# A graph-attention layer on one core: older groups ahead of the rounds, other round and tile sizes, shift steps in halves

### What does this kernel compute?

```python
x_t = x @ W2.T
er = (x * att_r).sum(-1)[dst]
el = ((concat([x[src], edge_attr]) @ W1.T) * att_l).sum(-1)
e = leaky_relu(er + el, 0.01)
alpha = exp(e - segment_max(e, dst)[dst]); alpha = alpha / segment_sum(alpha, dst)[dst]
out = segment_sum(x_t[src] * alpha[:, None], dst) + bias
out = layernorm(out) * ln_gamma + ln_beta
return layernorm(x + out)
```

### What was edited?

The sizes of the first tiles of the final stage, the last rounds, the place of the older group's work at a round, and the width of the shift steps' instructions are changed.

```diff
-    SIZES = (20, 32) + (TN,) * 13 + (28, 24)
+    SIZES = (12, 20, 28, 44) + (TN,) * 12 + (28, 24)
...
-    ROUNDS += [(KB - 1, b0, b1, lo) for b0, b1, lo in ((0, 32, 0), (32, 64, 32), (64, 82, 64), (82, 92, 64),
-                                                       (92, 98, 64))]
+    ROUNDS += [(KB - 1, b0, b1, lo) for b0, b1, lo in ((0, 32, 0), (32, 64, 32), (64, 72, 64), (72, 82, 64),
+                                                       (82, 90, 64), (90, 98, 64))]
...
             for n in range(NG + 2):          # ScalarE
+                rounds = ROUNDS_AT.get(n, ())
+                if n and rounds:
+                    squares(n - 1)
+                    roots(n - 1)
                 if n == JOIN:
                     run_exps(1, 0, NJ)
-                for r in ROUNDS_AT.get(n, ()):
+                for r in rounds:
                     weights(r)
...
-                if 0 <= n - 1 < NG:
+                if 0 <= n - 1 < NG and not rounds:
                     squares(n - 1)
                     roots(n - 1)
...
             for n in range(NG + 1):          # TensorE
                 if n == JOIN:
                     to_all(1, SA, 0, NJ)
+                rounds = ROUNDS_AT.get(n, ())
+                if n and rounds:
+                    through_weights(n - 1)
                 if n == LATE:
                     pe.wait_ge(s_fsq, 1)
-                for r in ROUNDS_AT.get(n, ()):
+                for r in rounds:
                     scores(r)
...
-                if n:
+                if n and not rounds:
                     through_weights(n - 1)
...
+            halves = cut(NW, 391)            # VectorE, shift steps; NW = 782
...
-                step(V.tensor_tensor(nui, nvi, nmi[i % 2], ALU.bitwise_and))
-                step(V.tensor_tensor(nvi, nvi, nui, ALU.bitwise_xor))
-                step(V.tensor_tensor(nvi[:, s:NW], nvi[:, s:NW], nui[:, 0:NW - s], ALU.bitwise_or))
+                for c in halves:
+                    ins = V.tensor_tensor(nui[:, c], nvi[:, c], nmi[i % 2][:, c], ALU.bitwise_and)
+                step(ins)
+                for c in halves:
+                    ins = V.tensor_tensor(nvi[:, c], nvi[:, c], nui[:, c], ALU.bitwise_xor)
+                step(ins)
+                for c in cut(NW - s, 391):
+                    ins = V.tensor_tensor(nvi[:, c.start + s:c.stop + s], nvi[:, c.start + s:c.stop + s], nui[:, c],
+                                          ALU.bitwise_or)
+                step(ins)
...
+            def norms_to(n):                 # VectorE, main loop: all norms up to n that are not yet done
+                while next_n[0] <= min(n, NG - 1):
+                    norms(next_n[0])
+                    next_n[0] += 1
...
+                if rounds:
+                    norms_to(n - 3)
                 if n == LATE:
-                    norms(n - 3)
                     run_rows()
                 for r in rounds:
                     scores(r)
-                    if r == rounds[0] and 0 <= n - 3 < NG and n != LATE:
-                        norms(n - 3)
+                    norms_to(n - 2)
                     weights(r)
...
-                if not rounds and 0 <= n - 3 < NG:
-                    norms(n - 3)
+                if not rounds:
+                    norms_to(n - 3)
```

More of the change, by code:

```diff
@@ L109, in gnn_resnorm @@
         ROUNDS_AT.setdefault(n, []).append(r)
-    assert sorted(ROUNDS_AT)[-3:] == [WAIT, JOIN, LATE] and all(ROUNDS[r][1] >= SA for r in ROUNDS_AT[JOIN])
+    assert sorted(ROUNDS_AT)[-4:] == [WAIT, JOIN - 1, JOIN, LATE] and all(ROUNDS[r][1] >= SA for r in ROUNDS_AT[JOIN])
     CH = 2000
@@ L1504, in windows_and_masks @@
                 step(V.tensor_tensor(crow[:, :], crow[:, :], erow, ALU.add))
+            next_n = [0]
+            def norms_to(n):
+                while next_n[0] <= min(n, NG - 1):
+                    norms(next_n[0])
+                    next_n[0] += 1
             for n in range(NG + 3):
```

### Where does the old version spend its time?

How to read it: one execution, slowest core, us unless ns; L and a number is a source line. 1 busy time by engine, 2 the same in 40 slices (tenths; PEclk the granted TensorE clock), 3 DMA queues, 4 the chain that set the end, 5 groups by cost and what they waited for, 6 DMA issues and landing times.

```text
span 938.1 us, 9922 instructions
## 1 busy us (share of the span) xinstructions
PE 375.7 (40%) x2274; PEld 350.6 (37%) x2274; DVE 776.5 (83%) x1781; ACT 533.0 (57%) x2027; POOL 627.6 (67%) x629
## 2 busy tenths in 40 slices
PE   1799799420676666667860654500000000000000
PEld 1689599400675666667860644400000000000000
DVE  7986999695778889888882877525999999999997
ACT  1322242100566666866761745404479999999997
POOL 4767887777777777777777740457777777777200
PEclk9996555555777778877875875555555555555555
DMA  5879448631523323323321321127656877887543
GB/s 202 316 231 320 135 125 304 164 95 41 188 60 67 71 62 66 72 64 67 78 64 33 69 44 26 42 72 265 227 196 219 300 268 270 292 305 254 179 156 147
DMA packets 90111, 144.36 MB, mean 154 GB/s; under 512 B 64564, under 2 KB 65675, under 8 KB 86110
## 3 DMA queue, kind: packets, MB, share of 16 engines
q1 hardware_dynamic: 62400, 86.76, 27.5%
q0 software_dynamic: 23184, 41.91, 16.4%
q10 hardware_dynamic: 4468, 15.07, 4.8%
HBM read 100.85 MB, written 46.03 MB: 157 GB/s over the span
## 4 chain that ended last, share of the span: by engine, by line
DVE 46%; POOL 23%; PE 12%; issue 10%; DMA 6%; ACT 3%; SPq 0%; DVEq 0%; POOLq 0%
POOL xs L734 19%; DVE prod L1563 8%; DVE xs L1556 6%; DVE xs L1553 6%; PE psA L1051 5%; DVE xs L1550 4%; PE psG L1062 4%; DVE xs L1549 3%; POOL xs L688 3%; DVE yard L1410 2%; DVE prod L1273 2%; DVE elb L1276 2%; DMA xs<-in_x_dram 2%; DVE yard L1424 2%; ACT yard L885 1%
## 5 line engine op out<-in xcount | busy, mean ns | idle before, releaser
L734 POOL DMA_INDIRECT xs<-in_x_dram,srcb x392 | 403.3, 1029 | 128.9 <-issue 127.1
L939 ACT ACTIVATE xs<-xs,arx 128x64 f32<-128x64 f32 (+1 forms) x748 | 249.6, 426 | 7.3 <-DVE arx L1571 7.3
L688 POOL DMA_INDIRECT xs<-slot_rows,qidx x196 | 195.2, 996 | 86.4 <-issue 57.6
L1051 PE MATMUL psA<-yard,xs 128*65 128x128 f32 x784 | 123.5, 318 | 28.3 <-DVE yard L1410 23.1
L1051 PEld LDWEIGHTS psA<-yard,xs 128*65 128x65 f32 x784 | 108.7, 165 | 33.0 <-DVE yard L1410 24.9
L1062 PE MATMUL psG<-w,yard 65*128 65x129 f32 x784 | 112.1, 298 | 0.2 <-DVE yard L1424 0.2
L1062 PEld LDWEIGHTS psG<-w,yard 65*128 65x128 f32 x784 | 107.0, 215 | 0.5 <-DVE yard L1424 0.5
L1410 DVE TENSOR_SCALAR yard<-iota,lrb,wb 128x128 f32<-128x128 f32 x392 | 106.0, 358 | 1.3 <-PE psA L1051 0.8
L872 ACT COPY yard<-psA 65x384 f32<-65x384 f32 x132 | 61.0, 462 | 72.6 <-PE psA L1051 53.1
L983 PEld LDWEIGHTS psG<-att,xs 128*128 128x128 f32 x416 | 92.4, 325 | 14.8 <-ACT xs L791 14.8
L983 PE MATMUL psG<-att,xs 128*128 128x2 f32 x416 | 88.1, 334 | 12.4 <-ACT xs L791 12.4
(11 more groups left out here) (256 smaller groups left out, 649.3 us busy)
## 6 DMA issues: line engine op xcount, KB each, us to landing
home<-in_x_dram SPq DMA_DIRECT2D x13, 1664.0 KB, 11.9
out_dram<-xs SPq DMA_DIRECT2D x13, 1664.0 KB, 6.8
slot_rows<-yard SPq DMA_DIRECT2D x64, 192.0 KB, 2.3
xs<-in_x_dram ACTq DMA_DIRECT2D x23, 512.0 KB, 4.4
yard<-in_x_dram SPq DMA_DIRECT2D x14, 832.0 KB, 7.6
xs<-in_x_dram,srcb POOLq DMA_INDIRECT x392, 2.4
xs<-slot_rows,qidx POOLq DMA_INDIRECT x196, 3.6
attr_rows<-in_edge_attr_dram SPq DMA_DIRECT2D x1, 3125.0 KB, 19.7
```

Source lines behind the costliest of these rows:

```text
L688: gp.indirect_dma_start(to, None, table, bass.IndirectOffsetOnAxis(ap=numbers, axis=0)).then_inc(s, 16)
L734: gp.indirect_dma_start(xs[:, g % RING, 0:D], None, x[:, :], bass.IndirectOffsetOnAxis(ap=srcb[:, g:g + 1], axis=0)).then_inc(s_gs[c % GS] ...
L939: ins = A.activation(wt[i % WR][0:np_, j, :], wt[i % WR][0:np_, j, :], ACT.Identity, bias=fin[i % FN][0:np_, 2, j:j + 1], scale=fin[i % FN ...
L1051: ins = T.matmul(psA[0:E1, u % 2, j * BK:(j + 1) * BK], xs[:, (k * EP + b0 + j) % RING, :], hotw[u % 4][:, j, :], start=True, stop=True)
```

### How long did it take before?

| | before |
|---|---|
| median of 3 runs | 938.18 us (938.15 to 939.76) |
| profiled execution: time / span | 939.82 / 938.1 us |
| busy: VectorE, GpSimd, ScalarE, TensorE | 776.5, 627.6, 533.0, 375.7 us |
| gathers of source rows, L734 (392) | 403.3 us busy, mean 1029 ns, 128.9 us idle before, 127.1 of it issue |
| gathers of node rows, L688 (196) | 195.2 us busy, mean 996 ns |
| chain of waits, by engine | VectorE 46%, GpSimd 23%, TensorE 12%, issue 10%, DMA 6% |

### What was expected?

GpSimd's gather stream was taken to bound the kernel up to the last rounds, VectorE the final stage. 938.2 - 5 (shift steps) - 3 (rounds) - 2.5 (final stage) = 927.7 us, 8 times in 10 between 920 and 935.

### Faster or slower?

New time over old: 1.0051, so slower.

The changed kernel takes 943.98 us (median of 5 runs, 941.0 to 944.5) against 938.18 us (936.61 to 939.76, 5 runs): ratio 1.0051, 95% interval 1.0039 to 1.0062. It is 0.5% slower (4.8 us by the ratio, 5.8 us by the medians), where 927.7 us had been forecast.

A forecast was written before the change was run, and what follows sets the result against it.

The forecast's parts named there:

- the extra round: Last quarter's rounds: the added round at block 72 was to cost 4 to 6 us.
- the gain of the new order: Older group's products ahead of rounds: maybe 2.5 us saved, about four times, in the last five rounds where VectorE is busy.
- mere slack in the middle of the loop: Gather-bound middle of the main loop: doing the older group's products ahead of a round buys only slack.
- the gain of order and rounds together: Main loop's rounds: new order and extra round together were to save 3 us net.
- strongest case for the other side: Gathers locked two to each longer shift step, squares delaying small rounds: 2 and 4 us lost, 2.5 won, 941.5 us; slower 0.06.
- halved shift steps: Shift steps: halves let GpSimd in between more often, 5 us saved; VectorE's some 2 us for 30 more instructions hides.
- gain in the final stage: First tiles: 60 instead of 52 nodes done by the 26th gather, 2.9 us less a small wait, 2.5 us saved.
- the bound: Final stage: VectorE bounds it; the gain was counted at the 26th gather.

### Why was the prediction wrong?

**The main cause is the added round.** The last quarter's softmax weights are made in six rounds instead of five, and the added one lies where nothing covers it. Alone on the kernel before, the new last rounds cost 6.4 us (944.8 against 938.3 us); with the old ones put back, the changed kernel turns from 0.5% slower to 0.27% faster (936.58 us). The prediction had allowed 4 to 6 us for the extra round, so this term was only a little too small. It had not looked at TensorE's clock: with the new last rounds alone, in the stretch from the sums behind the round at block 64 to the run factors (the first step of the repair of runs that cross blocks), the granted clock was 0.58 of full speed instead of 0.83, and nearly the same number of matmuls (78 and 76) kept TensorE busy for 17.75 us instead of 11.37 us. The rest are waits in a ring: scores wait for TensorE, TensorE for ScalarE's exponentials, the sums for VectorE's one-hot matrices. In the changed kernel the same stretch shows less of the clock (0.68 of full speed, 13.41 us for 68 matmuls). The Trainium skill (ScalarE: Activation LUTs, section "What ACT_TABLE_LOAD costs") puts the load itself at about 1283 ns; the trace agrees with 1.28 us, and the round pays it on its path when ScalarE has just taken roots.

**The step that failed worst is the gain of the new order.** Ahead of a round TensorE, ScalarE and VectorE now finish the older group. The prediction called this mere slack in the middle of the loop and gave it some 2.5 us at each of about four late rounds, ten in all; less 4 to 6 us for the extra round that is 4 to 6 us, of which it took 3 us as the gain of order and rounds together. For the rest it names only that small rounds move the idle time, without a price. Measured alone, the two cost 2.5 us (940.42 against 938.33 us, ratio 1.0027, 1.0013 to 1.0042) and 6.4 us, together a loss of 8.9 us: 11.9 of the 16.3 us between the forecast and the measured time. In place of slack in the middle the traces show a slower loop. In the changed kernel a typical round reads, in its timeline (start us, us, engine, line, operation, in brackets the wait ahead and what ended it):

```profile
337.00 0.19 DVE L1434 RECIPROCAL st<-st 128x6 f32<-128x6 f32 x1 [1.31 <-ACT st L773]
...
338.30 1.28 DVE L1280 TENSOR_TENSOR prod<-xs,vrow 128x512 f32<-128x512 f32 x2
...
348.46 5.32 PE L1055 MATMUL psA<-yard,xs 128*65 128x128 f32 x24 [1.75 <-DVE yard L1425]
350.04 0.47 ACT L872 COPY yard<-psA 65x384 f32<-65x384 f32 x1 [3.69 <-PE psA L1055]
...
354.55 0.47 ACT L872 COPY yard<-psA 65x384 f32<-65x384 f32 x1 [1.24 <-PE psG L1066]
...
358.15 0.19 DVE L1434 RECIPROCAL st<-st 128x6 f32<-128x6 f32 x1 [3.07 <-ACT st L773]
```

The same round in the kernel before:

```profile
333.90 1.29 DVE L1273 TENSOR_TENSOR prod<-xs,vrow 128x512 f32<-128x512 f32 x2
...
352.50 0.19 DVE L1419 RECIPROCAL st<-st 128x6 f32<-128x6 f32 x1 [3.34 <-ACT st L773]
```

VectorE now waits 1.31 us for ScalarE's roots before it may begin the scores at 338.30 us, since the older group must be done first; in the kernel before it began them without a wait. Behind the round TensorE runs 24 sums in a row, and ScalarE, whose squares are already made, waits for it (3.69 and 1.24 us); VectorE then waits 3.07 us for the next roots, nearly as long as the 3.34 us of before. So the wait behind the round stayed, and one ahead of it was added. From this round to the next VectorE waits 4.38 us for roots instead of 3.34 us, and the stretch grew by as much (26.66 instead of 25.61 us). From one quarter to the next these waits are 13.8 us instead of 7.6 us, and the changed loop takes 85.3 us (252.99 to 338.30) instead of 79.0 us (254.86 to 333.90). In the kernel before VectorE waited 17.6 us for gathers between 230 and 620 us, 17.3 us of it ahead of one round, at block 32 of the last quarter. With the new order no such wait is left and some 15 us more go into waits for roots, so the slack was spent rather than gained. The prediction had not asked whether the loop might become slower.

In the late rounds something was won, but less than ten. From the sums behind the last quarter's round at block 32 to the first gather of the final stage, two traces with the new last rounds take 108.2 us in the old order and two 104.2 us in the new one. With the old last rounds the old order takes 100.6 us in one trace and 97.9 us in another, and the new order 97.7 us in two, so there a gain is not clear. Part of this gain is work that the new order has already done at that point. Up to that point the new order alone is 3.0 us late (521.76 instead of 518.80 us).

The prediction's strongest case for the other side, 941.5 us, came nearer to the measured time, but not by the right means: it let the halved shift steps lose 2 us, which won, and had ScalarE delay the small late rounds by 4 us, where the loss lay in the middle of the loop and in the added round.

**The halved shift steps came out right.** Forecast 5 us, measured alone 3.9 us by the ratio (0.9958) and 4.6 us by the medians (934.51 against 939.14 us). 25 gathers instead of 20 start between 100 and 140 us. A whole shift step takes VectorE 3.87 us instead of 3.59 us, some 3 us for all ten where 2 us were forecast; this is outweighed, as the first sums of the main loop start at 237.11 us in the changed kernel instead of 240.62 us. Gathers take 1.31 and 1.67 us beside steps of 0.97 us, and 1.25 and 0.94 us beside halves of 0.52 us. The Trainium skill (SBUF — State Buffer, section "Who interferes with whom") says that a VectorE instruction with two SBUF inputs contends with a GpSimd instruction that reads SBUF, and also that such instructions were not seen to stall a DMA. These steps have two SBUF inputs, and the trace fits the first statement and not the second; whether the shared reads are the reason, no run here shows.

**The gain in the final stage, 2.5 us forecast, was not there.** The prediction counted 8 nodes more done by the 26th gather. That gather now lands in 9.53 us instead of 5.97 us, because smaller first tiles let a load of x start earlier (654.54 us instead of 670.60 us); with that load held back the wait of 6.84 us fell to 0.72 us. But the time stayed (944.76 us), as 5.14 us of waiting came back at the next tile. The step that failed is the bound: the stage begins to be VectorE's not at the 26th but at the 39th gather, and there VectorE was at most about 1 us late in the kernel before (tile start at 57.4 us behind the stage's first gather; 56.4 us where it had to wait). The stage took 318.7 us before and 319.1 us after. The tile sizes were not timed alone: the three other parts sum to 6.4 + 2.5 - 3.9 = 5.0 us, and the whole measured 5.8 us by the medians (4.8 us by the ratio), which leaves about nothing for them. The intervals of the four ratios together allow some 2.5 us either way, so the times alone do not exclude a small gain.

**What stays open.** How much of the added round is the clock and how much the waits was read from one trace (6.4 and 3.6 us of a stretch 9.96 us longer), not separated by a run; part of the longer stretch is given back behind it. The new last rounds are one more in number and also of other sizes (8, 10, 8, 8 instead of 18, 10, 6 blocks); no run separates the two.

### What carries over to other kernels?

Before splitting a stage that passes through all engines, price one more pass from a trace: here one more round in the last quarter cost 6.4 us. Look at the granted clock of the matmuls around each stop of TensorE as well: here those behind the stop of the added round ran at half of full speed. Work that stands on the chain of waits is only won if its engine has nothing else to be waited for; moving it ahead of another engine's work may lengthen that engine's path instead. Slack in one engine's wait is used up by whatever lengthens the loop in front of it: here 17.6 us of waiting for gathers went into some 15 us more of waiting for roots. When tiles are resized so that a consumer starts earlier, check the next arrivals as well as the first: the gain ends at the arrival for which the consumer has least slack.

### What did the hardware show that was not expected?

TensorE's granted clock did not follow its work closely. The kernel before with the new last rounds alone, in slices of 2 us (stretch, length, then busy us and instructions of PE, its weight loads, DVE, ACT, POOL, then granted clock as a share of 2.4 GHz, DMA share, GB/s):

```profile
552.00:554.00 2.00, 2.00 (x12) 2.00 (x11) 1.22 (x4) 1.34 (x9) 1.20 (x2) 0.50 0.55 115
554.00:556.00 2.00, 2.00 (x11) 2.00 (x10) 0.00 (x0) 1.97 (x9) 0.00 (x0) 0.50 0.29 16
...
558.00:560.00 2.00, 0.00 (x0) 0.00 (x0) 1.80 (x7) 1.95 (x14) 0.00 (x0) 1.00 0.00 0
...
566.00:568.00 2.00, 2.00 (x11) 2.00 (x10) 0.00 (x0) 0.68 (x2) 0.00 (x0) 0.50 0.00 0
```

The kernel before:

```profile
552.00:554.00 2.00, 2.00 (x12) 2.00 (x11) 1.93 (x8) 0.08 (x2) 1.70 (x2) 0.54 0.15 33
554.00:556.00 2.00, 2.00 (x21) 2.00 (x20) 0.84 (x4) 1.95 (x15) 0.12 (x1) 1.00 0.50 107
```

With the new rounds TensorE was busy from 548 to 556 us at 0.50 (1.2 GHz), had 1.00 (2.4 GHz) from 558 to 560 us while it did nothing and waited for exponentials, and was back at 0.50 when work came. In the kernel before, the full clock came at 554 us, in the midst of its work: 21 matmuls in a slice instead of 11.
